# Last sequence of a two-layer attention kernel: negated maxima sent per two heads, turned scores in head-pair order, sixteen tiles behind the scores

## The diff under test

It concerns the last sequence alone. The maxima are split and sent after every 8 tiles (two heads) instead of every 16 (four heads), so there are eight sendings with two DMAs each where there were four with four. The turned scores go through two heads' four key tiles before the next two heads' four, and follow the scores by 16 steps instead of 26. The values' matmuls of a block of four heads follow eight steps after its old place in the first two groups of heads, and two steps after the block's last tile in the other two. All that follows the attention stands ten steps earlier in the schedule. The loads of the query and key rows keep their place and order.

```diff
+LAST_LAG, LAST_PVLAG = 16, 8
...
+ATTENTION_LAST = [(at + 8 * q, (kind, q)) for q in range(H // PAIR) for at, kind in ((7, "negsplit"), (11, "neg"))]
+ATTENTION_LAST += [(at + (0, 16, 28, 42)[g], (kind, g)) for g in range(G) for at, kind in (
+    (40, "o"), (42, "osum"), (44, "oscale"))] + [(88, ("oback",)), (90, ("proj",))]
...
 GATED = [
-    (107, ("stats", 3)), (108, ("ln", 3)), (109, ("xmax",)), (110, ("fqx",)), (111, ("fmx",)), (120, ("xqT",)),
...
+    (97, ("stats", 3)), (98, ("ln", 3)), (99, ("xmax",)), (100, ("fqx",)), (101, ("fmx",)), (110, ("xqT",)),
...
+    for unit in UNITS:
+        u = step - (LAST_LAG if unit == LAST else LAG) - START[unit]
+        if 0 <= u < U:
+            return unit, u
+    return None
+def turned_tile(unit, u):
+    g, kt, h, a = (u // 16, u // 2 % 4, u // 8 % 2, u % 2) if unit == LAST else (u // 16, u // 4 % 4, u // 2 % 2, u % 2)
+    return NT * g + kt, 2 * h + a
+def last_of(unit, b):
+    return 16 * (b // NT) + 9 + 2 * (b % NT) if unit == LAST else HG * b + HG - 1
+def summed_at(step):
+    for unit in UNITS:
+        for b in range(U // HG):
+            at = START[unit] + HG * b + HG - 1 + LAG + PVLAG
+            if unit == LAST:
+                at = START[unit] + LAST_LAG + (HG * b + HG - 1 + LAST_PVLAG if b < U // HG // 2 else
+                                               last_of(unit, b) + PVLAG)
+            if step == at:
+                return unit, b
+    return None
+def neg_count(unit, n, h):
+    return unit * G + (n // 2 + int(n % 2 >= h) if unit == LAST else n + 1)
...
-        at = tile_at(step, LAG)
+        at = turned_at(step)
...
-        at = tile_at(step, LAG + PVLAG + 2 * half)
-        if at and at[1] % HG == HG - 1:
+        at = summed_at(step - 2 * half)
+        if at:
             whole = tile_at(step - 2 * half, 0) is not None
             if not (whole and half):
-                found.append((at[0], at[1] // HG, slice(HALF * half, T if whole else HALF * (half + 1))))
+                found.append((at[0], at[1], slice(HALF * half, T if whole else HALF * (half + 1))))
...
+        def wait_sent(engine, unit, n):
+            if upto("neg", unit, n) > 1:
+                before = (unit, n - 1) if n else (unit - 1, G - 1)
+                for h in range(HG):
+                    if neg_count(*before, h % 2):
+                        engine.wait_ge(neg_rows[h], 16 * neg_count(*before, h % 2))
...
-                        g = piece[1]
+                        g, hs = (piece[1] // 2, [piece[1] % 2]) if unit == LAST else (piece[1], range(2))
...
                             first = ROWS * a + NEG
-                            for h in range(2):
+                            for h in hs:
                                 at = 3 * NT * (2 * a + h)
                                 sp.dma_start(qx[slot][first:first + 8 * 3:8, 2 * g + h, :],
                                              negT[at:at + 3 * NT, :]).then_inc(neg_rows[2 * a + h], 16)
...
-                        g = piece[1]
-                        pool.wait_ge(max_done, upto("pair", unit, 8 * g + 7))
-                        if upto("neg", unit, g) > 1:
-                            for h in range(HG):
-                                pool.wait_ge(neg_rows[h], 16 * (upto("neg", unit, g) - 1))
-                        neg = negmax[:, unit % 2, 16 * g:16 * (g + 1)].rearrange("p (h t a) -> p a h t", a=2, h=2)
-                        split_in_three(pool, gp, lambda n: negparts_by_part[:, n], neg, negrest[:], negparts_ready)
+                        of = 8 if unit == LAST else 16
+                        first, last = of * piece[1], of * (piece[1] + 1)
+                        pool.wait_ge(max_done, upto("pair", unit, last // PAIR - 1))
+                        wait_sent(pool, unit, piece[1])
+                        hs = slice(first // 8 % 2, first // 8 % 2 + of // 8)
+                        neg = negmax[:, unit % 2, first:last].rearrange("p (h t a) -> p a h t", a=2, t=NT)
+                        split_in_three(pool, gp, lambda n: negparts_by_part[:, n, :, hs], neg, negrest[:, :, hs],
+                                       negparts_ready)
...
-                at = tile_at(step, LAG)
+                at = turned_at(step)
...
-                        b, hh = u // HG, u % HG
+                        b, hh = turned_tile(unit, u)
...
-                        if upto("neg", unit, piece[1]) > 1:
-                            for h in range(HG):
-                                act.wait_ge(neg_rows[h], 16 * (upto("neg", unit, piece[1]) - 1))
+                        wait_sent(act, unit, piece[1])
...
-                at = tile_at(step, LAG)
+                at = turned_at(step)
...
-                    slot, g, kt, hh = unit % 2, u // 16, u // HG % NT, u % HG
+                    b, hh = turned_tile(unit, u)
+                    slot, g, kt = unit % 2, b // NT, b % NT
                     h2 = 2 * g + hh // 2
                     if kt == 0:
                         for a in range(2):
-                            pe.wait_ge(neg_rows[2 * a + hh // 2], 16 * upto("neg", unit, g))
+                            pe.wait_ge(neg_rows[2 * a + hh // 2],
+                                       16 * neg_count(unit, h2 if unit == LAST else g, hh // 2))
...
-                        wait_copied(pe, ("turned", HG * b + HG - 1), unit)
+                        wait_copied(pe, ("turned", last_of(unit, b)), unit)
```

More of the change, by code:

```diff
@@ L80 @@
 GATED = [
-    (107, ("stats", 3)), (108, ("ln", 3)), (109, ("xmax",)), (110, ("fqx",)), (111, ("fmx",)), (120, ("xqT",)),
[L82 to L87, removed]
+    (97, ("stats", 3)), (98, ("ln", 3)), (99, ("xmax",)), (100, ("fqx",)), (101, ("fmx",)), (110, ("xqT",)),
+    (112, ("silu", 0)), (112, ("up", 0)), (113, ("silu", 1)), (113, ("up", 1)), (114, ("hid", 0)), (115, ("hid", 1)),
+    (116, ("hmax", 0)), (117, ("silu", 2)), (117, ("up", 2)), (118, ("hscale", 0)), (119, ("silu", 3)),
+    (119, ("up", 3)), (120, ("hrec", 0)), (121, ("hid", 2)), (122, ("hlow", 0)), (123, ("fqh", 0)), (124, ("hid", 3)),
+    (125, ("hmax", 1)), (126, ("hmagic", 0)), (127, ("fmh", 0)), (128, ("hscale", 1)), (129, ("hrec", 1)),
+    (130, ("hlow", 1)), (131, ("fqh", 1)), (132, ("hmagic", 1)), (133, ("fmh", 1)), (134, ("hqT", 0)),
+    (135, ("hqT", 1)), (137, ("hqT", 2)), (138, ("hqT", 3)), (139, ("down", 0)), (140, ("down", 1)),
 ]
@@ L104 @@
     LAST: [(-59, ("warm", 7, "count")), (-43, ("warm", 5, "stats1")), (-39, ("warm", 4, "rstd1")),
[L105 to L108, removed]
+           (89, ("warm", 5, "turned")), (97, ("warm", 5, "summed")), (98, ("warm", 5, "var3")),
+           (98, ("warm", 5, "rstd3")), (101, ("warm", 5, "xrec")), (102, ("warm", 7, "xm")), (111, ("warm", 3, "xq")),
+           (120, ("warm", 5, "hamax0")), (123, ("warm", 5, "hrec0")), (125, ("warm", 5, "hamax1")),
+           (130, ("warm", 5, "hrec1")), (131, ("warm", 5, "hv1")), (133, ("warm", 5, "hm1"))],
 }
@@ L115, in pieces_of @@
         return sorted([(-START[unit] - 32, ("load",))] + ATTENTION + PREPARE[1:] + ROUTE, key=lambda s: s[0])
-    return (ATTENTION + (PREPARE_LAST + GATED if unit == LAST else PREPARE + ROUTE)
+    return ((ATTENTION_LAST if unit == LAST else ATTENTION) + (PREPARE_LAST + GATED if unit == LAST else PREPARE + ROUTE)
             + (EXPERTS + LATER if unit == OWN else []) + (WEIGHTS if unit == LAST - 1 else []) + WARM.get(unit, []))
@@ L138, in tile_at, with turned_at @@
     return None
+def turned_at(step):
+    for unit in UNITS:
[20 more added lines that the diff above has]
+    return unit * G + (n // 2 + int(n % 2 >= h) if unit == LAST else n + 1)
 def banks():
@@ L155, in banks @@
                     turn += 1
-                elif tile_at(step, LAG):
+                elif turned_at(step):
                     of[piece, unit] = RING + wide % (BANKS - RING)
@@ L224, in ordinals @@
                 event("pair", at[0], at[1] // PAIR)
-        if (at := tile_at(step, LAG)) and at[1] % PAIR == 0:
+        if (at := turned_at(step)) and at[1] % PAIR == 0:
             for u in range(at[1], at[1] + PAIR):
```

## The program it belongs to

```python
x = L0_attn_x                                   # (8, 512, 128)
x = x + attn0(layernorm(x))                     # 16 heads of 8 channels
x = x + top1_experts(layernorm(x))              # 8 experts, each with a limited capacity
x = x + attn1(layernorm(x))                     # scores = einsum(k, q) * SCALE, softmax, v
x = x + fp4_gated_ffn(layernorm(x))             # blockwise FP4 rounding before each matmul
```

## Baseline

| what | before |
|---|---|
| median of 3 runs | 584.81 us (584.29 to 585.29) |
| profiled execution: its time, its span on the slowest core | 587.76 us, 586.0 us |
| TensorE busy (share of the span) | 477.9 us (82%) |
| VectorE busy | 462.2 us (79%) |
| ScalarE busy | 352.3 us (60%) |
| one maximum over a pair of score tiles, line 1114 | 1208 ns, x288 |
| one exponential over a turned tile, line 770 | 599 ns, x576 |
| one copy of the turned maxima, line 780 | 271 ns, x34 |
| SyncE's issue, lines 636 and 650, in the chain that ended last | 9% and 5% of the span |

### One profiled run, no edit

One profiled execution on the slowest core, in us unless ns is written; L12 is line 12 of the kernel. 1 busy time (PEld: TensorE's weight loads), 2 busy tenths in 40 slices (PEclk: granted clock), 3 DMA queues, 4 the chain that ended last, 5 costly groups with the idle time before them and its releaser, 6 DMA issues.

```text
span 586.0 us, 9941 instructions; the slowest of 8 cores (578.1 to 586.0 us)
## 1 busy us (share of the span) xinstructions
PE 477.9 (82%) x3133; PEld 149.9 (26%) x3133; DVE 462.2 (79%) x772; ACT 352.3 (60%) x690; POOL 180.8 (31%) x319
## 2 busy tenths in 40 slices
PE   5988689889898989997888789888889854788686
PEld 2322122222222222323212212221222620112233
DVE  6687598898889889895989898999992557892476
ACT  2126478678778868774777668677778120578111
POOL 7162036315332630443054226300215230000013
PEclk8999899899999999997999889999998995699998
DMA  1324300320121023011211310320000004000000
GB/s 36 86 48 130 76 24 14 69 58 3 30 65 45 3 65 74 2 31 44 65 40 34 67 40 2 73 47 4 1 3 3 1 13 92 13 3 2 1 1 18
DMA packets 24914, 20.85 MB, mean 36 GB/s; under 512 B 7512, under 2 KB 22432, under 8 KB 24864
## 3 DMA queue, kind: packets, MB, share of 16 engines
q1 hardware_dynamic: 24864, 20.23, 14.9%
HBM read 4.43 MB, written 0.26 MB: 8 GB/s over the span
## 4 chain that ended last, share of the span: by engine, by line
PE 41%; SPq 17%; DVE 15%; issue 11%; ACT 6%; DMA 6%; POOLq 3%; POOL 1%; DVEq 0%; ACTq 0%
PE ps_pv L942 15%; SPq L636 9%; PE ps_ring L922 9%; DVE negmax L1114 8%; SPq L650 5%; ACT prob L770 5%; DMA qkx<-negT 5%; PE ps_s L926 3%; PE ps_ring L983 3%; PE ps_pv L864 2%; PE ps_ring L858 2%; POOLq L506 1%; DVE pv_turned L1152 1%; PE ps_ring L1024 1%; SPq L639 1%
## 5 line engine op out<-in xcount | busy, mean ns | idle before, releaser
L1114 DVE TENSOR_REDUCE negmax<-ps_s 128x2 f32<-128x1024 f32 x288 | 343.2, 1208 | 50.2 <-PE ps_s L926 48.0
L770 ACT ACTIVATE prob<-ps_ring 128x512 f32<-128x512 f32 x576 | 304.9, 599 | 102.4 <-PE ps_ring L922 99.9
L922 PE MATMUL ps_ring<-qkx 64*128 64x512 bf16 x576 | 180.0, 393 | 52.4 <-DMA qkx<-negT 28.3
L926 PE MATMUL ps_s<-qkx 64*128 64x512 bf16 x576 | 179.1, 402 | 15.3 <-DMA qkx<-zeros 8.1
L942 PE MATMUL ps_pv<-prob,vx 128*32 128x512 f32 (+1 forms) x1264 | 162.3, 587 | 9.9 <-ACT prob L770 4.7
L922 PEld LDWEIGHTS ps_ring<-qkx 64*128 64x128 bf16 x576 | 39.7, 94 | 222.1 <-issue 99.1
L481 POOL TENSOR_TENSOR negparts<-negmax,one 128x16 bf16<-128x16 f32 x36 | 7.8, 216 | 201.6 <-DVE negmax L1114 201.6
L864 PE MATMUL ps_pv<-zeros,identb 128*128 128x512 bf16 x168 | 45.3, 404 | 12.3 <-POOL identb L668 2.6
L1152 DVE STREAM_TRANSPOSE pv_turned<-ps_pv 128x512 f32<-128x512 f32 x36 | 25.5, 709 | 28.7 <-PE ps_pv L942 28.7
L926 PEld LDWEIGHTS ps_s<-qkx 64*128 64x128 bf16 x576 | 36.8, 94 | 26.9 <-DVE negmax L1114 13.8
L942 PEld LDWEIGHTS ps_pv<-prob,vx 128*32 128x32 f32 x1264 | 26.2, 110 | 65.8 <-issue 36.9
(11 more groups left out here) (197 smaller groups left out, 396.2 us busy)
## 6 DMA issues: line engine op xcount, KB each, us to landing
qkx<-parts SPq DMA_DIRECT2D x216, 64.0 KB, 2.0
qkx<-negT SPq DMA_DIRECT2D x144, 3.0 KB
x_before<-in_x SPq DMA_DIRECT2D x8, 256.0 KB, 3.0
w_sb<-in_w SPq DMA_DIRECT2D x2, 512.0 KB
qkx<-zeros SPq DMA_DIRECT2D x28, 32.0 KB, 1.9
out<-prob SPq DMA_DIRECT2D x2, 128.0 KB, 1.7
raw<-in_wd SPq DMA_DIRECT2D x1, 176.0 KB, 2.4
wv<-in_wv SPq DMA_DIRECT2D x2, 64.0 KB, 3.1
```

Source lines behind the costliest of these rows:

```text
L770: sc.activation(prob[:, b % P_RING, hh, :], ps_side[bank], ACT.Exp).then_inc(copied[bank], 1)
L922: te.matmul(ps_side[bank], kx[slot][rows, h2, P * kt:P * (kt + 1)], qx[slot][rows, h2, :], start=True, stop=True).then_inc(filled[bank], 1)
L926: last = te.matmul(out, q, k, start=True, stop=True)
L1114: ve.tensor_reduce(negmax[:, unit % 2, u + 1 - PAIR:u + 1], ps_s[pair_place(unit, u)][:], X, ALU.max, negate=True).then_inc(max_done, 1)
```

## Measured

Run time went up by 1.2%.

The changed kernel took 591.66 us (median of 6 runs) against 585.05 us for the kernel before beside it (6 runs): a ratio of 1.0117, with a 95% interval of 1.0079 to 1.0155. It is slower, by about 6.6 us.

What follows compares the result with a forecast made beforehand. The prediction took SyncE's queue to hold the first turned scores and priced the stretches per VectorE pair: 0.8 us gained, 7.0 more, 6.1 less, about zero. With costs of 2 and 1 us it said 587.3 us, range 583.0 to 591.0.

Steps and rivals of the forecast that it cites:

- the first three terms: Last sequence's attention: start 0.8 us sooner, middle stretch 7.0 us more, tail 6.1 us less, together about zero.
- the lag itself would give about nothing: Last sequence's attention: start gains 0.8 us, five more middle pairs cost 7.0 us, five fewer tail pairs save 6.1 us.
- eight tight hand-overs would cost 2 us: From turning maxima to their turned scores: 5 steps, about 3.5 us, no slack at eight hand-overs instead of four; 2 us.
- the tail would lose 1 us, all of it by bunched values' matmuls: Later head groups: two 0.64 us halves per pair beside turned matmuls exceed the tail's 1.22 us per pair; 1 us.
- The strongest case for faster: Last sequence: hand-overs hide behind VectorE's backlog and the shorter tail pays in full, about 582.5 us; chance of faster 0.20.

## Afterwards

### Why the prediction was right in direction and wrong in size

**The main cause of the slower time is that the new order of the turned scores, with its eight sendings of maxima, made the work behind the first turned score 6.3 us slower than at the pace of before; the shorter lag, which was to pay for that, paid nothing, because SyncE's queue held the start.** The last sequence's attention, from the first maximum to the last transpose of sums, became 6.4 us longer (64.5 us against 58.0, means over eight cores), and the whole kernel 6.6 us (591.66 us against 585.05). It has three stretches: the start, until the first exponential; the shared stretch, in which scores and turned scores share the engines, until the last maximum; and the tail, until the last transpose. The terms, from the traces:

| term | us |
|---|---|
| first turned scores sooner (15.69 to 14.94) | -0.75 |
| five more pairs in the shared stretch, at the rate of before (26.52 / 19 = 1.396) | +6.98 |
| ten fewer tiles in the tail, at the rate of before (15.83 / 26 = 0.609) | -6.09 |
| the shared stretch slower than that rate (36.11 - 24 x 1.396) | +2.61 |
| the tail slower than that rate (13.43 - 16 x 0.609) | +3.69 |

The forecast had the first three terms and put 3 us where the last two measured 6.3; that it forecast a slower kernel rested on these 3 us alone. Its own terms add up to 3.1 us, which makes 587.9 us; why it said 587.3 it doesn't tell.

**That the lag itself would give about nothing: right.** The forecast said 0.8 us at the start, 7.0 us more in the shared stretch and 6.1 us less in the tail; the first three terms are -0.75, +6.98 and -6.09. The start and the counts of pairs and tiles are measured; the prices of the second and third term are the forecast's own, so they don't test it. What holds the start of the changed kernel is SyncE's queue, which issues the row loads until just before the first sending: on all eight cores the first maxima lay ready for 3.9 to 5.0 us. With the loads of the last head group moved behind that sending, the first exponential came 4.5 us sooner, that attention took 59.6 us instead of 64.5, and the kernel 587.33 us, 0.3% above the kernel before. So a lag of sixteen can pay, but not behind that queue. In the kernel before, the maxima were ready only 0.04 to 0.40 us before the queue came free, so the two could not be told apart there; that the queue alone holds the start became true with the change.

**That eight tight hand-overs would cost 2 us: about right.** A hand-over is the path from turning a head pair's maxima to the turned scores that use them. With a lag of 18, two more steps for each, the shared stretch fell from 36.1 to 33.1 us, 1.4 us of it for one pair fewer at the rate of before; by that estimate 1.6 us were the hand-overs. The tail had a part that the forecast didn't place: there TensorE's wait for the last maxima fell from 1.60 to 0.50 us, worth about 0.8 us. About 1 us of the 2.61 stays unexplained. That the ring of exponentials is to blame was tried and fell: the values' matmuls placed two steps sooner made the stretch 39.4 us. So did the clock's late rise: with the clock up when the stretch began it took 35.8 us.

**That the tail would lose 1 us, all of it by bunched values' matmuls: this is the step that failed.** The tail lost 3.69 us. The forecast counted two halves of 0.64 us per pair of turned tiles, which is their time at full clock, and had no term for the clock. In the head-pair order no block of four heads is whole before the second half of its group, so TensorE has little to do in the first half; it then waited 1.60 us for the last head pair's maxima, its granted clock fell from 1.00 to 0.50 (1.2 GHz) and half a block took 1.08 us. The Trainium skill, page "TensorE: Matmul & The Clock Gate", section "HAM oscillation — how this bites in real kernels", tells of a kernel whose matmuls start slow again after each wait for a DMA. The trace agrees, though the wait here, 1.60 us, is shorter than that kernel's waits of about 3 to 5 us. Nine added matmuls in that place kept the clock up: the tail fell from 13.4 us (mean) to 11.6 us on every core, so 1.8 us were the clock. The other 1.9 us are, by estimate, the tight last hand-over, about 0.8 us, and the bunching, about 1.0 us: with a lag of 18, on the three cores whose clock stayed at 1.00, 18 tiles took 11.98 us, where the pace of before makes 10.96. So the bunching itself was priced about right, and the clock was left out. With both repairs, the queue's and the clock's, the kernel took 584.86 us, a ratio of 1.0009 (0.9987 to 1.0032).

**That the order costs also at the old lag** shows where the loss sits: with a lag of 26 and the new order and sendings kept, the attention took 61.9 us and the kernel 589.51 us. The tail was 19.1 us against 15.8 before. So 3.9 of the 6.4 us stay when the lag is put back, and the other 2.5 fit the tight hand-overs (1.6 and 0.8 us). Part of the 3.9 is the clock again: on three cores it was 0.92 in the shared stretch and the attention took 60.0 to 60.3 us; on the five others it was 0.79 to 0.81 and the attention took 62.5 to 64.1 us. The order, the eight sendings and the values' matmuls, which followed six steps behind in that kernel's first two groups and two before, were not run apart, so how those 3.9 us divide between them is open.

The strongest case for faster, that the shorter tail pays in full (582.5 us), needed the hand-overs to hide and the tail's rate to hold; neither did. The range reached to 591.0 us and was missed by 0.7 us; the fallen clock, 1.8 us that the forecast left out, is more than that.

### What to carry to other kernels

Before a stage is started sooner, find what opens it: here a queue that issued 28 row loads ahead of the first small DMA made ten steps of lag worth nothing. A reorder that keeps every instruction can still thin out one engine's work over a stretch; for TensorE ask what the granted clock does there, and price the stretch at both levels. When a sending is halved, each half still has its own path (here a copy of 0.27 us, an issue of 0.7 to 0.8 us and a landing of 1.7 to 1.8 us), so count the steps of slack per hand-over and not the bytes.

### What was not expected of the hardware

The clock fell on all eight cores in the changed kernel's tail, but on none in the kernel before, although TensorE's idle time in front of it was only 1.59 to 1.62 us. With a lag of 18 that idle time was 0.50 to 0.53 us, and the clock still fell on five of the eight cores. In the run with matmuls added ahead of the turned scores the clock of core 4 was at 1.00 when they began and still fell to a mean of 0.60 some 6 us later, after a stretch with 0.67 us busy of 2.00; the shared stretch was 0.3 us shorter for it (mean over eight cores).
